# A graph layer with a routed expert layer: three columns of a block of router rows picked on chip, and the second bias in three bfloat16 terms

### What does this kernel compute?

```python
# x: (6250, 256); D = 256, HEADS = 4, NUM_EXPERTS = 4, hidden width 512
x = x + segment_sum((layernorm(x) @ W.T + b)[src], dst)       # 200000 edges
x_flat = layernorm(x)                                          # M = 6250 nodes
h = (x_flat @ W_gat).reshape(M, HEADS, NUM_EXPERTS)
src, dst = edges with loops                                    # 131072 + 6250
e = leaky_relu(a_src[src] + a_dst[dst], 0.2)
ee = exp(e - segment_max(e, dst)[dst])
alpha = ee / segment_sum(ee, dst)[dst]
agg = segment_sum(h[src] * alpha[:, :, None], dst) + b_gat
scores = layernorm(agg).reshape(M, HEADS, NUM_EXPERTS).mean(1) # top 2 of 4 experts
for ei in range(NUM_EXPERTS):
    hh = gelu(x_flat @ W1[ei] + b1[ei])
    out = out + g[ei] * (hh @ W2[ei] + b2[ei])                 # g: softmax of the top two
return x + out
```

### What was edited?

A block that has picks now leaves its last three columns to them and fetches 27. The picks' places between the expert matmuls are set by two tables: pick 0 after the second tile of the second layer, as before, pick 1 after the first part of the next expert's first layer and pick 2 after its fourth. VectorE splits the second layer's bias into three bfloat16 terms once, three DMAs put them on three partitions, and the bias matmul multiplies three rows of bfloat16 ones with them.

```diff
-    PICKS = 2
+    PICKS = 3
+    PICKS_DOWN = {1: 0}
+    PICKS_UP = {0: 1, 3: 2}
...
+        b2_parts = scratch[0:1, 0:3 * EXP * D // 2].bitcast(BF16).rearrange("p (a e c) -> p a e c", a=3, e=EXP)
...
+        b2_terms = sb("b2_terms", [3, EXP, D], BF16)
...
             load_chunk(NCH * CHT, REST)
+            sp.wait_ge(b2_split, 1)
+            for a in range(3):
+                sp.dma_start(b2_terms[a:a + 1, :, :], b2_parts[:, a, :, :]).then_inc(b2_in, 16)
...
-                        if f == 1 and e in rest:
-                            for m in range(1, PICKS):
-                                pick((i - 1) * GG + e - 1, m)
+                        if e in rest and f in PICKS_UP:
+                            pick((i - 1) * GG + e - 1, PICKS_UP[f])
...
-                        last = nc.tensor.matmul(y, ones[0:1, :], b2s[0:1, e, :], start=False, stop=True)
+                        if first and e == 0 and n == 0:
+                            pe.wait_ge(b2_in, 3 * 16)
+                        last = nc.tensor.matmul(y, ones_bf[:, :], b2_terms[:, e, :], start=False, stop=True)
...
-                        if n == 1 and e in picks:
+                        if e in picks and n in PICKS_DOWN:
                             pe.wait_ge(low_copied, j + 1)
-                            pick(j, 0)
+                            pick(j, PICKS_DOWN[n])
...
+            dve.wait_ge(w2_in, 16 * (4 + 3 * EXP))
+            for a in range(2):
+                done(V.tensor_copy(b2_parts[:, a, :, :], b2s[:, :, :]))
+                done(V.tensor_tensor(b2s[:, :, :], b2s[:, :, :], b2_parts[:, a, :, :], ALU.subtract))
+            V.tensor_copy(b2_parts[:, 2, :, :], b2s[:, :, :]).then_inc(b2_split, 1)
```

More of the change, by code:

```diff
@@ L234, in gnn_ffn_kernel @@
         onehot = mid[:, :].rearrange("p (r t c) -> p r t c", r=RING, t=WIN)
-        scratch = sb("scratch", [P, 64 * HQ // 2 + P * HQ // 2 + (RAW_W[1] + 1) // 2])
+        scratch = sb("scratch", [P, max(64 * HQ // 2 + P * HQ // 2 + (RAW_W[1] + 1) // 2, 3 * EXP * D // 2)])
         oh_hi = scratch[:, 0:64 * HQ // 2].bitcast(BF16).rearrange("p (q c) -> p q c", q=HQ)
@@ L365, in gnn_ffn_kernel @@
         low_ready, low_turned, low_copied = s("low_ready"), s("low_turned"), s("low_copied")
+        b2_split, b2_in = s("b2_split"), s("b2_in")
         rows_picked, rows_masked, rows_chosen = s("rows_picked"), s("rows_masked"), s("rows_chosen")
```

### What did one profiled run look like?

How to read it: one execution, slowest core, us unless ns; L and a number is a source line. 1 busy time by engine, 2 the same in 40 slices (tenths; PEclk the granted TensorE clock), 3 DMA queues, 4 the chain that set the end, 5 groups by cost and what they waited for, 6 DMA issues and landing times.

```text
span 3592.3 us, 51654 instructions
## 1 busy us (share of the span) xinstructions
PE 2634.5 (73%) x9057; PEld 1616.7 (45%) x9057; DVE 2379.4 (66%) x5884; ACT 1433.7 (40%) x4275; POOL 2564.5 (71%) x2692
## 2 busy tenths in 40 slices
PE   3776776777677676766766666998888888888856
PEld 2444444444444444444444444554444444444425
DVE  8767788887767777777777755565555555555546
ACT  5357666655444444444444422222222222222224
POOL 2467777777777777777777776777777777777761
PEclk8889899988887888888788886999999999999978
DMA  5134444444444444444444443221222222122246
GB/s 162 48 98 116 116 115 116 113 112 116 116 116 116 115 116 116 116 115 115 116 116 114 127 115 115 55 52 41 46 47 46 47 46 45 41 46 47 46 141 252
DMA packets 181279, 346.05 MB, mean 96 GB/s; under 512 B 48988, under 2 KB 113637, under 8 KB 181072
## 3 DMA queue, kind: packets, MB, share of 16 engines
q0 software_dynamic: 108832, 237.35, 26.5%
q1 hardware_dynamic: 70976, 105.23, 8.2%
q10 hardware_dynamic: 1264, 1.11, 0.1%
HBM read 283.33 MB, written 60.17 MB: 96 GB/s over the span
## 4 chain that ended last, share of the span: by engine, by line
POOL 39%; DMA 25%; issue 18%; DVE 7%; PE 5%; SPq 4%; ACT 2%; DVEq 0%; POOLq 0%; ACTq 0%
POOL big L722 26%; DMA gathered<-h_d,big 24%; POOL gathered L707 11%; SPq L555 4%; PE ps L1066 3%; POOL big L739 1%; ACT scratch L783 1%; PE ps L987 1%; DVE big L1515 1%; DVE big L1201 1%; DVE big L1202 1%; DVE big L1241 1%; DVE big L1814 1%; DVE big L1242 0%; DVE big L1231 0%
## 5 line engine op out<-in xcount | busy, mean ns | idle before, releaser
L707 POOL DMA_INDIRECT gathered<-h_d,big x1564 | 1484.0, 949 | 492.3 <-issue 276.3
L1066 PE MATMUL ps<-gathered,mid 128*128 x3512 | 1267.8, 496 | 575.3 <-SPq L552 337.6
L722 POOL DMA_INDIRECT big<-tab_d,big x1005 | 952.0, 947 | 306.3 <-issue 306.3
L1066 PEld LDWEIGHTS ps<-gathered,mid 128*128 128x128 f32 x3512 | 716.6, 226 | 945.6 <-issue 819.2
L1515 DVE TENSOR_TENSOR big<-big,ps 128x280 f32 x878 | 387.7, 442 | 368.9 <-PE ps L1066 354.8
L772 ACT ACTIVATE ps<-big 128x576 f32<-128x576 f32 (+3 forms) x342 | 222.2, 650 | 656.4 <-DVEq L1555 593.5
L1112 PE MATMUL ps<-late,weights 128*128 128x512 f32 (+1 forms) x832 | 391.4, 618 | 102.8 <-ACT gathered L908 96.0
L1492 DVE SCALAR_TENSOR_TENSOR mid<-ps,big,step_rows 128x256 f32<-128x256 f32 x878 | 415.1, 473 | 38.0 <-DVE big L1202 21.8
L1130 PE MATMUL ps<-weights,gathered 128*128 128x256 f32 x1568 | 387.3, 390 | 27.7 <-ACT gathered L908 27.7
L864 ACT ACTIVATE scratch<-digit_axis,big 128x128 bf16<-128x128 f32 x1024 | 395.5, 386 | 0.0
L863 ACT ACTIVATE scratch<-digit_axis,big 128x64 bf16<-128x64 f32 x1024 | 341.3, 333 | 32.9 <-PE ps L1072 32.8
(11 more groups left out here) (317 smaller groups left out, 2362.9 us busy)
## 6 DMA issues: line engine op xcount, KB each, us to landing
gathered<-h_d,big POOLq DMA_INDIRECT x1564, 2.8
y_d<-mid SPq DMA_DIRECT2D x48, 512.0 KB, 2.8
big<-tab_d,big POOLq DMA_INDIRECT x1005
sums_d<-big SPq DMA_DIRECT2D x35, 360.0 KB, 2.4
weights<-y_d SPq DMA_DIRECT2D x12, 1024.0 KB, 9.0
h_d<-gathered SPq DMA_DIRECT2D x25, 280.0 KB, 2.2
xT_d<-gathered SPq DMA_DIRECT2D x25, 256.0 KB, 2.0
big<-in_x SPq DMA_DIRECT2D x3, 2048.0 KB, 10.1
```

Source lines behind the costliest of these rows:

```text
L707: nc.gpsimd.indirect_dma_start(gathered[:, n % RING, t, :], None, h_d[:, :], bass.IndirectOffsetOnAxis(ap=tile_cols[c][:, at:at + 1], axis ...
L722: nc.gpsimd.indirect_dma_start(edge_ring[:, g, q, :], None, tab_d[:, :], bass.IndirectOffsetOnAxis(ap=gat_slot[:, g, q:q + 1], axis=0)).th ...
L1066: last = nc.tensor.matmul(ps_step[k % PRING], onehot[:, k % RING, t, :], flat[:, bass.ds(slot + t * DX, DX)], start=(t == 0), stop=(t == W ...
```

### What were the times without the change?

| | |
|---|---|
| median of three runs | 3595.81 us (3595.11 to 3597.74) |
| profiled execution, its own time | 3594.31 us |
| its span | 3592.3 us |
| busy: PE, DVE, ACT, POOL | 73%, 66%, 40%, 71% |
| POOL busy, 2800 to 3000 us | 151.29 us of 200 |
| PE busy, 2800 to 3000 us | 172.21 us of 200 |
| DVE busy, 2800 to 3000 us | 104.81 us of 200 |
| mean granted TensorE clock, 2800 to 3000 us | 0.93 |

### What was predicted before the run?

The prediction took GpSimd's row gathers to set the pace of the routing stage: 3595.8 us less 42.6 us for 34 gathers plus 2 us for a longer finish gives 3555 us, with 3549 to 3573 us eight times in ten.

### What happened to the run time?

New time over old: 0.9888, so faster.

| | before | after |
|---|---|---|
| median | 3595.46 us (3593.37 to 3597.74, 4 runs) | 3555.09 us (3554.18 to 3557.09, 4 runs) |
| ratio, 95% interval | | 0.9888 [0.9871, 0.9905] |
| profiled execution, its own time | 3594.31 us | 3554.18 us |
| its span | 3592.3 us | 3552.1 us |
| POOL, DVE, PE busy, 2800 to 3000 us | 151.29, 104.81, 172.21 us | 151.54, 144.88, 174.44 us |

The kernel is 40.4 us faster. Between the two profiled spans it is 40.2 us, and 39.1 us of them are there when the last gather of router rows begins.

The account below looks back on a forecast made before the run.

Parts of the forecast that it names:

- The 42.6 us of 34 gathers: GpSimd's row gathers in the routing stage: 1005 become 971, at 1.252 us each, 42.6 us off the path that sets the end.
- The allowance of 2 us for a longer finish: End of the routing stage: 2 us added to the forecast time for a longer finish of the last blocks.
- a loop of about 95 us per chunk: Picks' loop on TensorE and VectorE: about 95 us per chunk with the third pick, under 101.4 us, so GpSimd sets the pace.
- 2.5 us for every pick: Pick on TensorE: six records of 418 ns, 2.5 us, one more per block.
- some 4 us for the second choose in two experts of four: Picks' loop: TensorE waits some 4 us for VectorE's second choose in two experts of four.
- The 86 us that the hand tracing started from: Picks' loop before the change: 86 us per chunk in the timeline at 2250 to 2335 us, when rows were already there.
- The strongest way to the other side: Loop of picks and chooses: new waits lower TensorE's clock, chunk some 107 us, time about 3615 us; slower given 0.05.
- 7 us for it: Second-layer bias matmul on TensorE: bfloat16 gives back most of 16 x 0.69 us per chunk, an estimated 7 us.
- The split lies in slack: Bias split on VectorE: some 5 us, before the loop, where there is slack.

### Why was the prediction right?

**The main cause.** The time fell by 40.4 us because GpSimd, which fetches the router's rows one column at a time and never waits for anything else, has 34 gathers fewer to do at 1.25 us each. With 34 gathers left out and neither the third pick nor the cheaper bias in the kernel, it took 3554.2 us where the kernel before took 3596.9 us (ratio 0.9882); the change as a whole took 3555.1 us where the kernel before took 3595.5 us (ratio 0.9888).

**The 42.6 us of 34 gathers.** The prediction took (952.0 + 306.3) / 1005 = 1.252 us for each from the page. Measured from the start of the first gather to the start of the last, the stage became 39.4 us shorter. The difference is 3 us: the mean gather took 951 ns, not 947, over 971 of them, with the 944 ns of the median unchanged. More of them were long: 41 took over 1 us, 20 before, and what they took above the median is 5.8 us in all, 2.5 us before. The kernel with 27 columns fetched and two picks has 30 such gathers. What they waited for no run shows.

**The allowance of 2 us for a longer finish.** The sum came out within 0.1 us of the time, partly by luck. The allowance stood for a longer finish, and the finish is not longer. From the last gather's start to the first gather of node sums it is 15.0 us now and was 14.5, and from there to the end of the span it is 1.6 us shorter (131.9 us, 133.5 before): 1.1 us shorter in all. The gathers, in turn, saved 3.2 us less than the sum had. The two errors nearly cancel.

**GpSimd keeps the pace, with a loop of about 95 us per chunk.** This held with less room than the sum had: the size of the loop was the step that was off. Traced with 2.5 us for every pick, it came to 95 us; the changed kernel shows 98.8 us in the middle of the stage and 98.5 us on average over nine chunks (2343.5 to 3229.7 us). The sum left out the clock, which the prediction named only in its other side, and it started from a short chunk. The prediction had TensorE wait some 4 us for the second choose in two experts of four, and it does (3.93 us below), but it priced the pick that follows like any other. Two views of the changed kernel, the timeline of TensorE and the windows around its second slow pick (us, then busy time and count of PE, PEld, DVE, ACT, POOL, then the granted clock, the DMA share and GB/s):

```profile
2773.99 3.91 PE L1109 MATMUL ps<-late,step_iota 128*128 128x512 f32 x6 [4.11 <-DVE scratch L1652]
...
2802.72 4.37 PE L1109 MATMUL ps<-late,step_iota 128*128 128x512 f32 x6 [3.93 <-DVE scratch L1652]
2806.88 0.85 PE L1129 MATMUL ps<-ident,step_iota 128*128 128x128 f32 x3
2807.52 2.44 PE L1137 MATMUL ps<-weights,gathered 128*128 128x256 f32 x8
2809.90 0.28 PE L1140 MATMUL ps<-b_terms,ones_bf 3*128 3x256 bf16 x1
2810.10 2.00 PE L1137 MATMUL ps<-weights,gathered 128*128 128x256 f32 x8
2812.03 0.28 PE L1140 MATMUL ps<-b_terms,ones_bf 3*128 3x256 bf16 x1
2812.24 2.28 PE L1109 MATMUL ps<-late,step_iota 128*128 128x512 f32 x6
```

```profile
2798.00:2802.00 4.00, 0.80 (x2) 0.00 (x0) 3.97 (x4) 0.69 (x1) 3.09 (x4) 0.97 0.33 102
2802.00:2804.00 2.00, 1.28 (x2) 0.76 (x3) 0.67 (x1) 0.00 (x0) 1.39 (x3) 0.50 0.06 7
2804.00:2807.00 3.00, 3.00 (x6) 1.39 (x6) 0.00 (x0) 0.00 (x0) 2.39 (x3) 0.50 0.14 12
2807.00:2810.00 3.00, 3.00 (x13) 2.37 (x11) 2.73 (x2) 0.49 (x1) 2.09 (x4) 0.73 0.09 8
```

TensorE had been idle for 3.93 us when its granted clock read 0.50, the lower of its two levels (1.2 GHz), and the pick that came next took 4.37 us; the pick at 2812.24 us took 2.28 us. From 2343.5 to 3229.7 us every chunk has two such slow picks, of 3.75 to 4.37 us, each after a wait of 3.8 to 4.5 us for VectorE. VectorE waits for the slow pick in turn, so the loop pays for it: the two of this chunk took 3.7 us more than two of 2.28 us, and 3.3 us more than two of the prediction's 2.5. The measured loop is 3.5 to 3.8 us above 95. The sizes fit, but the clock is not shown to be all of it. The 86 us that the hand tracing started from are the kernel's first chunk with rows already there (84.7 us between the copies that end it), and that one has five picks where a later one has six. In the changed kernel the same chunk has seven picks, two of them slow, and took 95.3 us; with nine picks, two of them slow, the next one took 98.8 us. No run sets the two parts apart. The waits of 1.28 us for ScalarE had no such effect: eight first-layer matmuls behind one of them took 3.70 us (at 2528.02 us, granted clock 1.00), where eight behind a wait of 3.96 us for ScalarE took 6.64 us (at 3318.09 us, granted clock 0.50 at their start). The Trainium skill (TensorE: Matmul & The Clock Gate, "HAM oscillation") describes such a pattern in another kernel: bursts of matmuls that start at the lower clock after each wait for a DMA. By that rule, the trace agrees, with VectorE in the DMA's place.

**The strongest way to the other side: the loop grows past GpSimd.** The prediction gave it some 107 us per chunk and 3615 us, if each new wait lowered TensorE's clock. That condition came true, as the two slow picks of a chunk show, but they took the loop to 98.5 us and no further. The figures nearly describe the kernel with three picks and the bias left in float32: 104.4 us per chunk and 3613.2 us. The line between gain and loss is thus the bias. Between the start of a bias matmul and the start of what follows, the float32 bias took 0.63 us in the kernel before, and the bfloat16 one takes 0.20 us (2809.90 to 2810.10 above):

```profile
2809.57 0.69 PE L1131 MATMUL ps<-b2s,ones 1*128 1x256 f32 x2
2810.20 2.28 PE L1101 MATMUL ps<-late,step_iota 128*128 128x512 f32 x6
```

16 times a chunk that is 6.9 us, of which 5.9 us show in the loop (104.4 less 98.5). The prediction had 7 us for it, and counted it in the loop, but did not say that the gain stood or fell with it. Alone, with two picks and 28 columns fetched, the same bias changes nothing: 3596.4 us, ratio 1.0001 [0.9991, 1.001]. The Trainium skill (FP8 and Floating Point Precision, "TensorE Precision Notes") says that a true float32 matmul takes four passes through the array; the trace has a factor of three for this small one, 0.63 against 0.20 us, with what lies between two matmuls in both.

**The split lies in slack.** The prediction put the split of the bias, some 5 us on VectorE, before the loop and at no cost. It held: the first gather of router rows began at 2187.5 us, 0.3 us later than before, and the experts' short first chunk ended at 2248.2 us, where it had ended at 2249.7.

**What the prediction did not see.** It did not price the loop's late start, and that was harmless, but barely. The loop starts after GpSimd, with rows already there, and gains only 3.0 us per chunk on it (98.5 against the 101.5 us of 81 gathers). It caught up after 3100 us, where VectorE's waits for rows are. With a fourth column left out, and nothing added for it, GpSimd would need 78 x 1.253 = 97.7 us per chunk; the kernel became 16 us faster and not 42.5.

### What carries over to other kernels?

When one engine sets a stage's pace, the price of work moved off it is read from the chain of the engines that take it, wait by wait, and not from their busy shares: here TensorE and VectorE were 87% and 73% busy when the loop between them had 3.0 us in 101.5 left. A change that is worth nothing alone can be what lets another one pay: compare the third pick with the float32 bias (+16 us), the bfloat16 bias with two picks (0) and both (-40 us). And in such a chain a wait of about 4 us of TensorE is priced together with the slow work behind it.

### What did the runs show of the hardware?

An indirect gather of 128 rows of 96 bytes costs GpSimd 0.948 us and 0.305 us before the next one, at three loads of VectorE: 948 ns each from 2600 to 3000 us with VectorE 53% busy in the kernel before, 57% with 27 columns and two picks, and 73% in the changed kernel. The groups of the first two:

```profile
L722 POOL DMA_INDIRECT big<-tab_d,big x320 | 303.2, 948 | 97.5 <-issue 97.5
```

```profile
L724 POOL DMA_INDIRECT big<-tab_d,big x320 | 303.3, 948 | 97.5 <-issue 97.5
```

The Trainium skill (GPSIMD Engine Reference, "Key points") says that GpSimd shares its SBUF interfaces with VectorE, with contention from VectorE instructions in a mode that uses two ports or with two inputs in SBUF. The work added here is mostly the choose, a masking pass with one of its two tensors in PSUM and a reduction of one tensor, so that these runs hardly test that contention; the mean gather in this stretch shows no cost of it.

VectorE's sum over the 50 strided values of each of 24 columns (1200 elements in) takes 3.035 us, twice the 1.46 us of the masking pass over the same 1200 elements that reads PSUM, so two thirds of a choose are the reduction.
